# Value products behind the attention of the squares they replace, first-layer chunks together at the end of the turn

## The edit

On TensorE and ScalarE each value group follows the attention of its square, the first norm's transposes and their copy come right behind the output projection, and all twelve up chunks come last, with scores 0 behind the third and scores 1 behind the eighth. The value groups are front names now, the up chunks are the tail. VectorE subtracts the low half of xT earlier. A value copy now waits for the attention that reads the same part of `vd`. The prologue takes the same order.

```diff
-FRONT_BANKS, TAIL_BANKS = (0, 1), (2, 3, 4, 5)
+FRONT_BANKS, TAIL_BANKS = (0, 1), (3, 4, 5, 2)
 BANK_O, BANK_H, BANK_PT = 2, 3, (4, 5)
-FRONT_UPS = 4
 VALUES = [f"v{n}" for n in range(PAIRS)]
 UPS = [f"up{n}" for n in range(UP)]
-PREP = ["T1", "k0", "k1", "k2", "q0", "q1", "q2"] + VALUES
-FRONT = ["y", "T2", "T1", "gate", "k0", "k1", "k2", "q0", "q1", "q2"] + UPS[:FRONT_UPS]
-TAIL = VALUES + UPS[FRONT_UPS:]
-FRONT_LAST = ["y", "T2", "gate"] + UPS[:FRONT_UPS]
+PREP = ["T1", "v0", "v1", "k0", "k1", "v2", "k2", "q0", "q1", "q2", "v3"]
+FRONT = ["y", "T1", "v0", "T2", "v1", "gate", "k0", "k1", "v2", "k2", "q0", "q1", "q2", "v3"]
+TAIL = UPS
+FRONT_LAST = ["y", "T2", "gate"]
 FIRST_TURN = -2
-assert len(FRONT) % 2 == 0 and len(TAIL) % 4 == 0 and len(UPS[FRONT_UPS:]) % 4 == 0
+assert len(FRONT) % 2 == 0 and len(TAIL) % 4 == 0
 
 
 def valid(s):
...
             def values(u, n):
 
+                if n == 0:
+                    copied(pe, u, "T1")
                 ps = take(u, f"v{n}")
                 wv = [w[:, 2 * HEADS * D:].rearrange("p (h o d) -> p o h d", o=2, d=D) for w in wqkv_hl]
                 for j in range(2):
@@ -488,8 +489,6 @@
                 transpose_tiles(u, "T2", that, ident)
 
             def keys(u, chunks):
-                if chunks[0] == 0:
-                    copied(pe, u, "T1")
                 for c in chunks:
                     project(u, f"k{c}", HEADS * D + c * 128)
 
...
@@ -531,6 +533,8 @@
 
                 if up:
                     out_project(u, d + 1)
+                if prepared:
+                    first_norm(u, d + 3)
                 down(0)
                 if attended:
                     scores(made, d + 2, 2)
@@ -538,16 +542,19 @@
                 down(1)
                 if attended:
                     attend(made, d + 2, 0)
+                if prepared:
+                    values(u, 0)
+                if attended:
                     turn_probs(made, d + 2, 1)
                 if up:
                     second_norm(u, d + 1)
-                if prepared:
-                    first_norm(u, d + 3)
                 if attended:
                     scores(made, d + 2, 3)
                 down(2)
                 if attended:
                     attend(made, d + 2, 1)
+                if prepared:
+                    values(u, 1)
                 if up:
                     gate_scores(u)
                 if attended:
@@ -557,6 +564,7 @@
                 if attended:
                     attend(made, d + 2, 2)
                 if prepared:
+                    values(u, 2)
                     keys(u, (2,))
                     queries(u, (0,))
                 down(3)
@@ -566,21 +574,18 @@
                     queries(u, (1, 2))
                 if attended:
                     attend(made, d + 2, 3)
-                if up:
-                    ffn_up(u, (0,))
+                if prepared:
+                    values(u, 3)
+                if up:
+                    ffn_up(u, range(0, 3))
                 if prepared:
                     scores(u, d + 3, 0)
-                for n in range(PAIRS):
-                    if up and n + 1 < FRONT_UPS:
-                        ffn_up(u, (n + 1,))
-                    if prepared:
-                        values(u, n)
-                if up:
-                    ffn_up(u, range(FRONT_UPS, (FRONT_UPS + UP) // 2))
+                if up:
+                    ffn_up(u, range(3, 8))
                 if prepared:
                     scores(u, d + 3, 1)
                 if up:
-                    ffn_up(u, range((FRONT_UPS + UP) // 2, UP))
+                    ffn_up(u, range(8, UP))
 
             turns(pe, turn)
             for e in range(E):
@@ -625,8 +630,10 @@
                     ps = full(u, f"{name}{c}")
                     done(u, f"{name}{c}", copy(dst[:, c, 0:T], ps[:, 0:T]))
 
-            def values_copy(u, n):
+            def values_copy(u, n, s):
                 ps = full(u, f"v{n}")
+                if not first(s):
+                    act.wait_ge(heads_done, (s - 1) * PAIRS + n + 1)
                 for odd in range(2):
                     r = slice(SLOT * odd, SLOT * odd + SLOT)
                     ins = copy(vd[r, 2 * n:2 * n + 2, :, odd * D:odd * D + D].rearrange("p w h d -> p (w h) d"),
...
@@ -690,19 +700,23 @@
                 if attended:
                     exponentials(d + 2, 0)
                     exponentials(d + 2, 1)
+                if prepared:
+                    xT_copy(u)
                 down(0)
                 if attended:
                     probT_copy(d + 2, 0)
                 down(1)
+                if prepared:
+                    values_copy(u, 0, d + 3)
                 if attended:
                     probT_copy(d + 2, 1)
                 if up:
                     tT_copy(u)
                 if attended:
                     exponentials(d + 2, 2)
-                if prepared:
-                    xT_copy(u)
                 down(2)
+                if prepared:
+                    values_copy(u, 1, d + 3)
                 if attended:
                     probT_copy(d + 2, 2)
                 if prepared:
@@ -712,6 +726,7 @@
                 if attended:
                     exponentials(d + 2, 3)
                 if prepared:
+                    values_copy(u, 2, d + 3)
                     chunk_copies(u, "k", k, (2,))
                     chunk_copies(u, "q", q, (0,))
                 down(3)
@@ -719,15 +734,9 @@
                     probT_copy(d + 2, 3)
                 if prepared:
                     chunk_copies(u, "q", q, (1, 2))
-                if up:
-                    gelus(u, (0,))
-                for n in range(PAIRS):
-                    if up and n + 1 < FRONT_UPS:
-                        gelus(u, (n + 1,))
-                    if prepared:
-                        values_copy(u, n)
-                if up:
-                    gelus(u, range(FRONT_UPS, UP))
+                    values_copy(u, 3, d + 3)
+                if up:
+                    gelus(u, range(UP))
 
             turns(act, turn)
             for e in range(E):
@@ -937,6 +946,8 @@
                     probabilities(d + 2, 0)
                 if up:
                     norm_stats(x1, st2, mv2, stats2, mean2, d + 1)
+                if prepared:
+                    xT_low(u, d + 3)
                 if attended:
                     probabilities(d + 2, 1)
                 if up:
@@ -946,8 +957,6 @@
                     outputs_copy(d + 2, 0)
                 if up:
                     tT_low(u, d + 1)
-                if prepared:
-                    xT_low(u, d + 3)
                 if attended:
                     probabilities(d + 2, 2)
                     outputs_copy(d + 2, 1)
```

More of the change, by code:

```diff
@@ L101, in __init__ @@
         elif turn >= STRIPS - 3:
-            self.front, self.tail = FRONT_LAST, UPS[FRONT_UPS:]
+            self.front = FRONT_LAST
         full = min(turn, STRIPS - 3) + 1
@@ L108, in __init__ @@
         self.started = started // 2
-        self.tail_started = (max(full, 0) * len(TAIL) + last * len(UPS[FRONT_UPS:])) // 4
+        self.tail_started = (max(full, 0) + last) * len(TAIL) // 4
         self.before = None
@@ L513, in _ @@
             pe.wait_ge(halved, 1)
-            keys(u, range(CHUNKS))
+            values(u, 0)
+            values(u, 1)
+            keys(u, (0, 1))
+            values(u, 2)
+            keys(u, (2,))
             queries(u, range(CHUNKS))
-            for n in range(PAIRS):
-                values(u, n)
+            values(u, 3)
             pe.wait_ge(mirror_step, 1)
@@ L675, in _ @@
             xT_copy(u)
-            chunk_copies(u, "k", k, range(CHUNKS))
+            values_copy(u, 0, 0)
+            values_copy(u, 1, 0)
+            chunk_copies(u, "k", k, (0, 1))
+            values_copy(u, 2, 0)
+            chunk_copies(u, "k", k, (2,))
             chunk_copies(u, "q", q, range(CHUNKS))
-            for n in range(PAIRS):
-                values_copy(u, n)
+            values_copy(u, 3, 0)
             act.wait_ge(halved, 2)
@@ L702, in turn @@
                     exponentials(d + 2, 2)
+                down(2)
                 if prepared:
-                    xT_copy(u)
-                down(2)
+                    values_copy(u, 1, d + 3)
                 if attended:
```

## What the kernel has to compute

```python
# x: (16, 56, 56, 96), float32
x = x + shifted_window_attention(layernorm(x))   # 7x7 windows shifted by 3, 12 heads of 32,
                                                 # relative position bias, softmax, output projection
t = x.reshape(16, 3136, 96)
h = gelu(einsum('bsd,edh->ebsh', layernorm(t), w1) + b1)      # 4 experts, 96 -> 384
y = einsum('ebsh,ehd->ebsd', h, w2) + b2                      # 384 -> 96
t = t + einsum('bse,ebsd->bsd', top2_of_softmax(layernorm(t) @ gate_w + gate_b), y)
```

## Baseline

| | before |
|---|---|
| median of 3 runs | 4919.78 us |
| profiled execution, its own time | 4916.26 us |
| its span | 4914.5 us |
| granted TensorE clock | 0.999 |
| TensorE busy | 4780.7 us (97%) |
| VectorE busy | 3711.6 us (76%) |
| ScalarE busy | 3019.0 us (61%) |
| GpSimd busy | 2085.3 us (42%) |
| one ScalarE copy of half a value group, 1024 of them | 481 ns |
| one GELU of a chunk, 1536 of them | 587 ns |

### Its profile

One profiled execution on the slowest core, in us unless ns is written; L12 is line 12 of the kernel. 1 busy time (PEld: TensorE's weight loads), 2 busy tenths in 40 slices (PEclk: granted clock), 3 DMA queues, 4 the chain that ended last, 5 costly groups with the idle time before them and its releaser, 6 DMA issues.

```text
span 4914.5 us, 143904 instructions
## 1 busy us (share of the span) xinstructions
PE 4780.7 (97%) x52484; PEld 3679.9 (75%) x52484; DVE 3711.6 (76%) x9895; ACT 3019.0 (61%) x6016; POOL 2085.3 (42%) x2444
## 2 busy tenths in 40 slices
PE   6999999999999999999999999999999999999998
PEld 4777777777777777777777777777777777777776
DVE  7777777777777777777777777777777777777775
ACT  4666666666666666666656666666666666666665
POOL 2444444444444444444444444444444444444444
PEclk9999999999999999999999999999999999999999
DMA  2111111111111111111111111111111111111110
GB/s 45 31 27 27 27 31 27 27 27 31 27 27 27 28 30 27 27 26 31 26 28 26 32 26 28 26 32 26 27 27 31 27 27 27 31 27 27 27 30 14
DMA packets 233620, 137.59 MB, mean 28 GB/s; under 512 B 183595, under 2 KB 233499, under 8 KB 233596
## 3 DMA queue, kind: packets, MB, share of 16 engines
q1 hardware_dynamic: 230744, 135.68, 11.7%
q10 hardware_dynamic: 2852, 1.58, 0.1%
HBM read 40.80 MB, written 19.27 MB: 12 GB/s over the span
## 4 chain that ended last, share of the span: by engine, by line
PE 53%; ACT 22%; DVE 19%; issue 4%; ACTq 1%; DMA 0%; DVEq 0%; SPq 0%; POOL 0%; POOLq 0%
PE mm L378 16%; PE mm L477 13%; PE ps_s L415 9%; ACT vd L614 9%; DVE that L750 7%; ACT hT L670 7%; PE mm L442 6%; DVE rowsum L783 4%; PE mm L426 3%; ACT prob L639 3%; DVE prob L787 3%; PE mm L385 3%; ACT L639 3%; DVE st L741 2%; PE mm L400 2%
## 5 line engine op out<-in xcount | busy, mean ns | idle before, releaser
L477 PE MATMUL mm<-w2s,hT 128*112 128x96 f32 x12288 | 1298.2, 262 | 2.8 <-ACT yb L614 2.7
L477 PEld LDWEIGHTS mm<-w2s,hT 128*112 128x112 f32 x12288 | 1258.1, 178 | 48.1 <-issue 39.3
L670 ACT ACTIVATE hT<-mm,drop 128x392 f32<-128x392 f32 x1536 | 824.7, 587 | 188.6 <-PE mm L378 177.5
L980 POOL TENSOR_TENSOR ve<-mv,eps 112x4 f32<-112x4 f32 x256 | 51.6, 202 | 2011.8 <-DVE mv L745 2011.5
L991 POOL TENSOR_TENSOR biased<-yb,b2s 112x384 f32<-112x384 f32 x512 | 546.9, 1068 | 696.7 <-ACT yb L614 696.7
L766 DVE SCALAR_TENSOR_TENSOR prob<-ps_s,score_scale,bias 128x392 f32<-128x392 f32 (+1 forms) x1024 | 488.2, 518 | 376.7 <-PE ps_s L415 369.8
L614 ACT ACTIVATE probT<-mm 128x392 f32<-128x392 f32 (+1 forms) x1024 | 369.4, 413 | 595.9 <-PE mm L426 595.9
L614 ACT ACTIVATE yb<-mm 112x384 f32<-112x384 f32 x512 | 251.0, 490 | 771.0 <-PE mm L477 771.0
L415 PE MATMUL ps_s<-kd,q 128*64 128x196 f32 x6144 | 623.7, 336 | 12.7 <-DVE prob L766 2.6
L378 PE MATMUL mm<-tT_high,w_high 97*128 97x392 f16 x1536 | 516.2, 336 | 43.6 <-ACT vd L614 41.9
L1001 POOL TENSOR_TENSOR acc<-acc,weighted 112x384 f32<-112x384 f32 x512 | 511.6, 999 | 40.2
(11 more groups left out here) (124 smaller groups left out, 8402.2 us busy)
## 6 DMA issues: line engine op xcount, KB each, us to landing
kd<-k SPq DMA_DIRECT2D x512, 147.0 KB, 2.9
x_in<-in_x SPq DMA_DIRECT2D x384, 42.0 KB
xr<-in_x SPq DMA_DIRECT2D x384, 42.0 KB
out<-acc SPq DMA_DIRECT2D x384, 42.0 KB
x_in<-in_x SPq DMA_DIRECT2D x128, 21.0 KB
xr<-in_x SPq DMA_DIRECT2D x128, 21.0 KB
out<-acc SPq DMA_DIRECT2D x128, 21.0 KB
w1s<-in_w ACTq DMA_DIRECT2D x1, 576.0 KB
```

The costliest lines, as they stand in the source:

```text
L477: ins = nc.tensor.matmul(ps_h[0:TP, t * C:(t + 1) * C], hT[:, e * EC + j, t * TP:(t + 1) * TP], w2s[:, e * EC + j, :], start=(j == 0), sto ...
L670: done(u, f"up{n}", nc.scalar.activation(hT[:, n, 0:T], ps[:, 0:T], ACT.Gelu, scale=drop[:, 1:2]))
```

## Forecast, written ahead of the run

TensorE, busy 97% of the span, was taken to bound the kernel. Per turn 2.6 us added less 1.0 to 1.2 removed, net 1.4, times 126 turns 176 us, gave 5095 us; predicted 5090 us, range 4980 to 5180.

## Measured

Change in run time: +9.3%.

The changed kernel took 5378.18 us (median of 4 runs, 5377.2 to 5380.46) against 4921.15 us (4918.16 to 4924.93) of the kernel before: ratio 1.0929, 95% interval 1.091 to 1.0948. That is 457 us, or 3.6 us in each of the 128 turns, and it lies above the predicted range.

What follows compares the result with a forecast made beforehand.

Steps and rivals of the forecast that it cites:

- TensorE would stall about 2.1 us in each turn for xhat: Before the first norm's transposes, behind the out projection: VectorE needs 11.3 us to xhat, TensorE 9.2; stall 2.1 us a turn.
- The wait costs its own length and nothing more: At the transposes' wait for xhat: the sum counts about 2.1 us a turn, with no term for later work.
- Query chunk 0 would stall 0.5 us for value group 2's copies: Query chunk 0 takes value group 2's bank: copies take 0.96 us, TensorE has one 0.5 us key chunk; stall 0.5 us.
- About 0.5 us a turn of old waits would go: Waits for ScalarE (41.9 us) and before the second norm's transposes (27.7 us) mostly go, about 0.5 us a turn.
- Fewer switches would give 0.5 us a turn: On TensorE: fewer switches between kinds of product and closer chunk spacing may give 0.5 us more, an estimate.
- The way named to the other side: VectorE reaches xhat before the projection ends, gate and statistics done in unseen gaps: 4850 us; chance of faster 0.12.

## Afterwards

### Why the prediction missed the size

The forecast was 5090 us (4980 to 5180), slower, for a stall that the early transposes bring. The kernel was slower, at 5378 us. The main cause of the loss is one wait with its consequence: TensorE waits for xhat, the normalised input of the strip that is prepared next, which VectorE makes and the first norm's transposes read. The wait costs 286 us itself and 234 us through TensorE's clock, which falls behind it in nearly every turn. With the scores moved early enough for xhat and nothing else changed, the kernel took 4904.27 instead of 5378.18 us.

Step by step:

- **TensorE would stall about 2.1 us in each turn for xhat.** Right: 2.28 us in the turn shown, 286.4 us in all (265 from the forecast times 126). The reason was also right: with scores 0 so close ahead of the transposes, VectorE works from its logits to xhat without a pause and is late. From the start of scores 0 to the end of xhat it took 11.6 us (2593.28 to 2604.90) where 11.3 were forecast, and TensorE reached the end of the projection in 9.4 us (2602.68) where 9.2 were. Moving the transposes alone, with value groups, chunks and scores left where they were, brought no repeated wait for xhat (4986.72 us). The other part alone, value groups and chunks taken out from between scores 0 and scores 1 with the transposes at their old place, was not run; by the rows of the kernel before, xhat was done 10.0 us ahead of the old place of its transposes (2417.27 to 2427.27).
- **The wait costs its own length and nothing more.** This is the step that failed: the sum had no term for what TensorE does behind the wait, and took all later work at the old durations. In fact the granted clock went from 0.99 to 0.50 at the end of the wait, and in the turn shown the first down group took 4.79 us where the next, the same 24 matmuls, took 2.51 us. With 13 throwaway products in the wait, so that the transposes came not a moment earlier, the clock was 1.0 and the time 5144.46 us: 234 us are the clock's alone, more than the 198 us by which the result lies above the range.
- **Query chunk 0 would stall 0.5 us for value group 2's copies.** The mechanism was right, the size was off: 1.05 us, 132.6 us in all. The forecast took only the copies' length against the key chunk's. But the copies did not start when the group was ready: the last product of the group ended at about 2626.9 us and the first copy began at 2627.47. ScalarE's own order has the exponentials of square 3 ahead of them, and these waited 0.64 us for VectorE, as ScalarE's timeline in the changed kernel shows.

```profile
2626.86 0.71 ACT L646 ACTIVATE prob<-prob 128x588 f32<-128x588 f32 x1 [0.64 <-DVE prob L784]
2627.47 0.96 ACT L619 ACTIVATE vd<-mm 64x384 f32<-64x384 f32 x2
```

- **About 0.5 us a turn of old waits would go.** They went: 41.9 and 27.7 us, both gone from their places. They were worth more than that, because the view of waits counts only the time in which no matmul is in flight. From start to start, the chunks that waited for the value copies in the kernel before stood 0.33 and 0.66 us behind the ones ahead of them, where 0.17 us is the usual step: 0.66 us too much, of which the view counts 0.33.

```profile
2410.56 0.33 PE L378 MATMUL mm<-tT_high,w_low 97*128 97x392 f16 x1
2410.89 0.34 PE L378 MATMUL mm<-tT_high,w_high 97*128 97x392 f16 x1
...
2411.23 0.33 PE L378 MATMUL mm<-tT_high,w_low 97*128 97x392 f16 x1
2411.89 0.34 PE L378 MATMUL mm<-tT_high,w_high 97*128 97x392 f16 x1 [0.33 <-ACT vd L614]
```

- **Fewer switches would give 0.5 us a turn.** About right, though the time alone seems to say more. Outside the idle time and the clock the changed kernel needs 5378 - 286 - 133 - 234 = 4725 us, against 4921 - 70 = 4851 us before, 126 us less. A second way to it that does not use the clock term: with the scores early the kernel took 4904 us with 169 us in the two waits, 4735 us without them, 116 us under 4851. The starts of the matmuls, as means of 100 turns, say where this comes from. The switches between kinds of product account for 0.6 us a turn: a value group between two chunks made the turn 0.71 us longer (0.88 us from chunk to chunk less 0.17), and between an attention and what follows it 0.50 us (1.33 less 0.83). The old waits account for 0.6 us that the view of waits does not count, and the two new waits take 0.35 us back in the same way. That is about 0.9 us a turn, or 114 us.

The sum that holds is 4921 - 70 (old waits) - 126 (closer spacing) + 286 (xhat) + 133 (query chunk 0) + 234 (clock) = 5378 us. The 126 is its remainder, so the sum closes by construction; the 116 us and the 114 us are its checks. Without the clock's term the time would have been the 5144 us that was measured with the wait filled, inside the predicted range. That this is so close to the forecast is in part luck: query chunk 0 was taken 70 us too low and the gain of the regrouping 63 us too low, and the two nearly cancel. The forecast also took 1.2 us a turn as removed where its own two terms give 1.0; with 1.0 its sum would be about 5120 us, also inside the range.

The way named to the other side, 4850 us because xhat would be ready in time, did not happen here: VectorE's rows have no idle time ahead of xhat, so the gate and the statistics had no gap to hide in. It shows where the change could have gone: with the scores early and key chunk 2 ahead of value group 2 the time was 4810.62 us, 2.25% under the kernel before.

### What to carry to other kernels

When products are regrouped on the busiest engine, count, for every result that a second engine makes in between, the time from its input's product to its use on both engines: the length of the turn stays, but one stretch of it gets shorter, and that decides. A wait of TensorE of a few microseconds that comes back in each turn can be priced twice, once for its length and once for the half clock behind it; here the two were 286 and 234 us. Filling the wait with throwaway products tells the two apart. A view that counts idle time undercounts a wait; the step from start to start, compared with an undisturbed one, gives its whole price. For a bank that changes hands, look at what stands ahead of the copy in the copying engine's own order, not only at the length of the copy.

### What the runs showed of the hardware that was not expected

- A wait of 2.28 us in a TensorE that is otherwise nearly always busy brought the granted clock from 0.99 to 0.50, and the half level lasted some 6.7 us under full work in the turn shown. It did so behind 124 of the 126 waits of the changed kernel. The same wait did not always do it: with key chunk 2 ahead of value group 2 the clock stayed up behind 15 waits of this length. It also stayed up behind the first two waits of the changed kernel, 2.39 and 1.73 us. The second of them, with the down group behind it at 2.60 us:

```profile
110.29 0.68 PE L384 MATMUL mm<-rolls,xhat 112*96 112x112 f32 x4 [1.73 <-DVE xhat L759]
110.89 2.60 PE L478 MATMUL mm<-w2s,hT 128*112 128x96 f32 x24
```

  Waits of 0.28 us at the same place and of 1.05 us before query chunk 0, both in the kernel with the scores early, left the mean clock at 0.999.
- The same VectorE operation with two tensor inputs took twice as long while GpSimd worked. In the changed kernel's timeline:

```profile
2606.56 0.77 DVE L796 TENSOR_TENSOR prob<-prob,rowinv 128x588 f32<-128x588 f32 x1
...
2608.82 0.75 DVE L792 TENSOR_REDUCE rowsum<-prob 128x12 f32<-128x588 f32 x1
...
2609.87 1.54 DVE L796 TENSOR_TENSOR prob<-prob,rowinv 128x588 f32<-128x588 f32 x1
```

  GpSimd was busy 0.00 us from 2606 to 2608, 1.39 us from 2608 to 2610 and 1.45 us from 2610 to 2612. The sum of a row, which reads one tensor, was no slower beside it (0.75 us). The Trainium skill, "GPSIMD Engine Reference", section "Specifications", lists the SBUF interfaces as shared with VectorE, with contention for VectorE's instructions that have two SBUF inputs or use a two-port mode. These rows agree, though no run here was made to isolate it.
